# Clearing of a count table split over two engines, and a three-part split moved to TensorE and ScalarE

### What is the reference?

```python
def _gin_conv(h, src, dst, W, b, num_nodes):
    agg = jax.ops.segment_sum(h[src], dst, num_segments=num_nodes)
    return jax.nn.relu((h + agg) @ W + b)
...
x = _layernorm(x + _L0_gnn_ref(x, edge_index, L0_gnn_W1, L0_gnn_b1, L0_gnn_W2, L0_gnn_b2), axis=-1)
```

### What does the change do?

GpSimd clears rows 0 to 11 of the table, ScalarE rows 12 to 24 by copying a zero, in three places of its program. The array of zeros is made first on VectorE. The products x W1 are multiplied at the start of counting instead of in preparation, into PSUM banks 4 to 7, which counting doesn't use. ScalarE rounds them to the first bf16 part ahead of unit 0; TensorE takes this part off in place with a matrix of -1/512 on the diagonal ahead of unit 1, ScalarE rounds the second part, and the same follows for the third part at unit 3. GpSimd keeps one small memset. The transposed nodes wait in the memory of another array.

```diff
--- before.py
+++ after.py
@@ -228,22 +228,23 @@
     o_b += UT * 128
     wide = NB * UL * UT // 2
     is_col = [mem[:, o_b + i * wide:o_b + (i + 1) * wide].bitcast(BF16).rearrange("p (j c) -> p j c", j=UT) for i in range(2)]
-    pairs_t = mem[:, o_b:o_b + 13 * NP]
-    sel4, shift, first_row = (mem[:, o_b + 13 * NP + i * P:o_b + 13 * NP + (i + 1) * P] for i in range(3))
-    o_b += max(2 * wide, 13 * NP + 3 * P)
+    pairs_t = ebias[:, :, :].rearrange("p t h -> p (t h)")[:, 0:13 * NP]
+    sel4, shift, first_row = (mem[:, o_b + i * P:o_b + (i + 1) * P] for i in range(3))
+    o_b += 2 * wide
+    minus_s = mem[0:NP, o_b:o_b + 63].bitcast(BF16)
+    o_b += 63
     lastp, iota3, kcol, kmod = (mem[:, o_b + i * 20:o_b + i * 20 + n] for i, n in enumerate((TK, UL - 1, 1, 1)))
     o_b += 80
     assert o_b <= at_fbo
     q_i, q_f, rem = (mem[:, at_x0 + i * T:at_x0 + (i + 1) * T] for i in range(3))
     q_i = q_i.bitcast(I32)
     assert 3 * T <= at_counts - at_x0
-    first_y, rest_y = hid[:, :, :], agg[:, :, :]
 
     prep_sems = [sem(f"prep_{n}") for n in (
-        "pads ident_made consts cast_d cast_s cast_t turned_d kept_d turned_s kept_s small based x_turned x_kept x_times "
+        "pads ident_made consts cast_d cast_s cast_t turned_d kept_d turned_s kept_s small based x_turned x_kept "
         "nv_turned nv_kept").split()]
     (pads, ident_made, consts, cast_d, cast_s, cast_t, turned_d, kept_d, turned_s, kept_s, small, based, x_turned, x_kept,
-     x_times, nv_turned, nv_kept) = prep_sems
+     nv_turned, nv_kept) = prep_sems
     in_dst, in_src, in_x, in_nv, in_typ = (sem(f"in_{n}") for n in "dst src x nv typ".split())
 
     def load_tiles(eng, to, flat, w, s):
@@ -252,6 +253,8 @@
         eng.wait_ge(pads, 1)
         eng.dma_start(to[0:fr, fk, :], flat[fk * P * c:full * c].rearrange("(r c) -> r c", c=c)).then_inc(s, 16)
         eng.dma_start(to[fr:fr + 1, fk, 0:rest * w], flat[full * c:E * w].rearrange("(r c) -> r c", r=1)).then_inc(s, 16)
+
+    count_rows = counts_flat.rearrange("p (a n) -> p a n", a=NB)
 
     with nc.Block() as block:
         @block.sync
@@ -272,11 +275,12 @@
             pool.iota(kcol, [[0, 1]], base=0, channel_multiplier=1, allow_small_or_imprecise_dtypes=True).then_inc(consts, 1)
             pool.iota(iota_l[:, :], [[1, UL]], base=0, channel_multiplier=0, allow_small_or_imprecise_dtypes=True)
             pool.iota(icols, [[1, NB * UL]], base=0, channel_multiplier=0)
-            for a0 in range(0, NB * CW // 4, CW // 2):
-                pool.memset(counts_flat[:, a0:min(a0 + CW // 2, NB * CW // 4)], 0.0)
+            for a in range(0, 12):
+                pool.memset(count_rows[:, a, :], 0.0)
 
         @block.vector
         def _(v):
+            v.memset(zeros[:, :], 0.0)
             v.memset(dst_raw[:, TK - 1, :], N)
             v.memset(src_raw[:, TK - 1, :], 0)
             v.memset(typ_raw[:, TK - 1, :], 0)
@@ -284,7 +288,6 @@
             v.memset(pair_w1, 0.0).then_inc(pads, 1)
             for w in (pair_w2, pair_z, *pair_f, pair_fo):
                 v.memset(w, 0.0)
-            v.memset(zeros[:, :], 0.0)
             v.memset(shift, 0.0)
             v.memset(ones1[:, :], 1.0)
             dve(v, v.memset(first_row, 0.0))
@@ -294,6 +297,7 @@
                           ident[:, :].rearrange("p (a b) -> p a b", b=UT)[:, :, 0:1].to_broadcast([P, P // UT, UT]))
             v.tensor_copy(shift.rearrange("p (a b) -> p a b", b=UT)[:, :, 1:UT],
                           ident[:, :].rearrange("p (a b) -> p a b", b=UT)[:, :, 0:UT - 1])
+            v.tensor_scalar(minus_s[:, 0:NP], ident[0:NP, 0:NP], -1.0 / ONE, None, ALU.mult)
             v.wait_ge(consts, 1)
             dve(v, v.tensor_scalar(kmod, kcol, 64.0, -64.0, ALU.is_ge, ALU.mult))
             dve(v, v.tensor_tensor(kcol, kcol, kmod, ALU.add))
@@ -351,12 +355,6 @@
             pe.wait_ge(kept_s, 1)
             nv2 = nv_rows.rearrange("p k (c d) -> p k d c", d=2)
             turn_rows(lambda k: nv2[:, k, 0, :], (2, 3), nv_turned)
-            pe.wait_ge(x_kept, 1)
-            for q in range(12):
-                pe.matmul(bank[(6, 7, 0)[q // 4]][0:NP, (q % 4) * P:(q % 4 + 1) * P], pairs_t[:, q * NP:(q + 1) * NP],
-                          pair_w1, start=True, stop=True)
-            pe.matmul(bank[1][0:NP, 0:D], pairs_t[0:D, 12 * NP:13 * NP], pair_w1[0:D, 0:D], start=True, stop=True
-                      ).then_inc(x_times, 1)
             pe.wait_ge(nv_kept, 1)
             turn_rows(lambda k: nv2[:, k, 1, :], (2, 3), nv_turned)
             pe.wait_ge(nv_kept, 2)
@@ -372,6 +370,11 @@
             load_tiles(act, src_raw, src, 1, in_src)
             load_tiles(act, typ_raw, edge_type_4, 1, in_typ)
             act.dma_start(eb_b[:, :], edge_bias.rearrange("k h -> (k h)").partition_broadcast(P)).then_inc(in_typ, 16)
+            def clear(a0, a1):
+                for a in range(a0, a1):
+                    act.copy(count_rows[:, a, :], zeros[0:NP, 0:1].to_broadcast([NP, CW // 4]))
+
+            clear(12, 17)
             act.wait_ge(turned_d, 1)
             keep_rows(dst_f, (0, 1)).then_inc(kept_d, 1)
             act.wait_ge(in_typ, 64)
@@ -379,17 +382,14 @@
             act.wait_ge(small, 1)
             act.copy(base_r, bank[5][:, 0:TK])
             act.copy(last_r, bank[5][:, 8:8 + TK])
+            clear(17, 20)
             act.wait_ge(x_turned, 1)
             for c in range(3):
                 act.copy(pairs_t[:, c * 4 * NP:(c + 1) * 4 * NP], bank[(6, 7, 0)[c]][:, 0:4 * NP])
             act.copy(pairs_t[0:D, 12 * NP:13 * NP], bank[1][0:D, 0:NP]).then_inc(x_kept, 1)
+            clear(20, 25)
             act.wait_ge(nv_turned, 1)
             keep_rows(nvec[:, :, 0], (2, 3)).then_inc(nv_kept, 1)
-            act.wait_ge(x_times, 1)
-            for c in range(4):
-                m = min(8, NB - 8 * c)
-                act.activation(first_y[:, 8 * c:8 * c + m, :], bank[(6, 7, 0, 1)[c]][0:NP, 0:m * D].rearrange("p (b d) -> p b d", d=D),
-                               ACT.Copy, scale=ONE)
             act.wait_ge(nv_turned, 2)
             keep_rows(nvec[:, :, 1], (2, 3)).then_inc(nv_kept, 1)
             act.wait_ge(nv_turned, 3)
@@ -1101,6 +1101,14 @@
                 step(Group(i, o))
 
     spread, counted, kept_u, added_u = sem("spread"), sem("counted"), sem("kept_u"), sem("added_u")
+    y_ready, y_kept = sem("y_ready"), sem("y_kept")
+
+    def y_banks():
+
+        for c in range(4):
+            m = min(8, NB - 8 * c)
+            yield bank[4 + c][0:NP, 0:m * D], slice(8 * c, 8 * c + m)
+
     with nc.Block() as block:
         @block.vector
         def _(v):
@@ -1135,7 +1143,21 @@
 
         @block.tensor
         def _(pe):
+            def less(k):
+                pe.wait_ge(y_kept, k + 1)
+                for y, b in y_banks():
+                    mm = pe.matmul(y, minus_s[:, 0:NP], xb0[:, b, k * D:(k + 1) * D], start=False, stop=True, skip_group_check=True)
+                mm.then_inc(y_ready, 1)
+
+            for q in range(12):
+                pe.matmul(bank[4 + q // 4][0:NP, (q % 4) * P:(q % 4 + 1) * P], pairs_t[:, q * NP:(q + 1) * NP],
+                          pair_w1, start=(q % 4 == 0), stop=True, skip_group_check=True)
+            pe.matmul(bank[7][0:NP, 0:D], pairs_t[0:D, 12 * NP:13 * NP], pair_w1[0:D, 0:D], start=True, stop=True,
+                      skip_group_check=True).then_inc(y_ready, 1)
+
             def step(u):
+                if isinstance(u.n, int) and u.n in (1, 3):
+                    less(u.n // 2)
                 pe.wait_ge(spread, done(u))
                 prior(pe, kept_u, u, 4)
                 for j in range(UT):
@@ -1150,23 +1172,22 @@
 
         @block.gpsimd
         def _(pool):
-            def then(ins):
-                pool_done.by(ins)
-                pool_done.all(pool)
-
-            x0 = [xb0[:, :, k * D:(k + 1) * D] for k in range(3)]
             pool.memset(xb0[:, :, 3 * D:3 * D + 1], ONE)
-            then(pool.tensor_copy(x0[0], first_y))
-            then(pool.tensor_tensor(rest_y, first_y, x0[0], ALU.subtract))
-            then(pool.tensor_copy(x0[1], rest_y))
-            pool.tensor_tensor(x0[2], rest_y, x0[1], ALU.subtract)
 
         @block.scalar
         def _(act):
             firsts = []
 
+            def part(k):
+                act.wait_ge(y_ready, k + 1)
+                for y, b in y_banks():
+                    ins = act.activation(xb0[:, b, k * D:(k + 1) * D], y.rearrange("p (b d) -> p b d", d=D), ACT.Copy, scale=ONE)
+                ins.then_inc(y_kept, 1)
+
             def step(u):
                 first = firsts[u.o]
+                if isinstance(u.n, int) and u.n in (0, 1, 3):
+                    part((u.n + 1) // 2)
                 act.wait_ge(counted, done(u))
                 prior(act, kept_u, u, 1)
                 prior(act, added_u, u, 4)
```

### What did one profiled run look like?

How to read it: one execution, slowest core, us unless ns; L and a number is a source line. 1 busy time by engine, 2 the same in 40 slices (tenths; PEclk the granted TensorE clock), 3 DMA queues, 4 the chain that set the end, 5 groups by cost and what they waited for, 6 DMA issues and landing times. The chain is left out here.

```text
span 2931.5 us, 50336 instructions
## 1 busy us (share of the span) xinstructions
PE 1908.2 (65%) x13146; PEld 1537.4 (52%) x13242; DVE 1649.7 (56%) x3945; ACT 1466.1 (50%) x5977; POOL 1555.6 (53%) x1612
## 2 busy tenths in 40 slices
PE   4666689984888887777878755255555555555552
PEld 2222269973666666666656654244444444444442
DVE  8999966683444544445444443355555555555534
ACT  2333310023656665666666520366666666666660
POOL 3000000015777777777777700577777777777740
PEclk9999999995878989989898875555555555555555
DMA  2000000014555555555555510222222222222210
GB/s 50 1 0 0 0 9 1 2 50 124 141 140 143 141 143 142 144 143 144 142 143 144 138 34 20 76 71 69 68 71 68 68 70 68 69 70 68 68 39 12
DMA packets 157107, 226.54 MB, mean 77 GB/s; under 512 B 79654, under 2 KB 118597, under 8 KB 157013
## 3 DMA queue, kind: packets, MB, share of 16 engines
q0 software_dynamic: 62720, 180.33, 22.3%
q1 hardware_dynamic: 92525, 44.28, 5.5%
q10 hardware_dynamic: 1768, 0.81, 0.1%
HBM read 215.83 MB, written 9.43 MB: 77 GB/s over the span
## 5 line engine op out<-in xcount | busy, mean ns | idle before, releaser
L2520 POOL DMA_INDIRECT mem<-rows_d,src_i x784 | 768.2, 980 | 255.6 <-issue 237.9
L2520 POOL DMA_INDIRECT mem<-kv_d,src_i x784 | 741.2, 945 | 297.6 <-issue 238.7
L3023 ACT ACTIVATE mem<-mem 128x16 f32<-128x16 f32 x3136 | 632.7, 293 | 3.2
L2742 ACT ACTIVATE mem<-psum,ab 128x512 f32<-128x512 f32 x294 | 201.6, 686 | 400.2 <-PE psum L2689 248.6
L2760 ACT ACTIVATE mem<-mem 128x64 f32<-128x64 f32 x1568 | 383.7, 336 | 0.0
L3004 PE MATMUL psum<-ident,mem 8*128 8x8 f32 x784 | 183.4, 359 | 271.8 <-DVE mem L2941 271.8
L3004 PEld LDWEIGHTS psum<-ident,mem 8*128 8x128 f32 x784 | 174.0, 323 | 298.2 <-DVE mem L2941 298.2
L2714 PEld LDWEIGHTS psum<-mem 128*128 128x128 f32 x1568 | 276.5, 209 | 94.4 <-issue 87.3
L2607 DVE TENSOR_REDUCE mem<-mem 128x8 f32<-128x512 f32 x98 | 67.4, 688 | 420.4 <-ACT mem L2747 420.4
L1142 PE MATMUL psum<-mem 128*125 128x500 bf16 x784 | 209.2, 390 | 144.7 <-DVE mem L1129 121.8
L2689 PE MATMUL psum<-mem,abd 128*128 128x512 f32 x392 | 241.9, 702 | 85.0 <-ACT mem L2742 85.0
(11 more groups left out here) (333 smaller groups left out, 3101.5 us busy)
## 6 DMA issues: line engine op xcount, KB each, us to landing
mem<-rel_d SPq DMA_DIRECT2D x392, 64.0 KB
mem<-rows_d,src_i POOLq DMA_INDIRECT x784
mem<-kv_d,src_i POOLq DMA_INDIRECT x784
win<-split_d SPq DMA_DIRECT2D x392, 7.5 KB
mem<-flag_d SPq DMA_DIRECT2D x196, 8.0 KB
rows_d<-agg SPq DMA_DIRECT2D x3, 627.0 KB
rows_d<-hid SPq DMA_DIRECT2D x3, 627.0 KB
mem<-rows_d SPq DMA_DIRECT2D x1, 1562.5 KB
```

The costliest lines, as they stand in the source:

```text
L2520: pool.indirect_dma_start(self.rows[u][:, j, 0:self.width], None, self.tab, bass.IndirectOffsetOnAxis(ap=src_i[:, c:c + 1], axis=0)).then_ ...
L2742: act.activation(to, bank[src_bank][:, :], ACT.Relu, bias=ab[:, i:i + 1]).then_inc(out, 1)
L3023: ins = act.activation(out[:, j, c], r[:, j, D + h * HD:D + (h + 1) * HD], ACT.Copy, scale=out[:, j, D + h:D + h + 1])
```

### How long did it take before?

| | us |
|---|---|
| median of 3 (lowest to highest) | 2932.83 (2932.39 to 2936.35) |
| the profiled execution: time, span | 2934.47, 2931.5 |
| granted TensorE clock over the span | 0.748 of full |
| first unit of counting begins on VectorE | 37.85 |
| last comparison of counting begins | 387.54 |
| two first-column additions in the steady state, at | 376.37 and 378.11 |
| VectorE busy between 200 and 300 | 100.00 |
| ScalarE busy between 200 and 300 | 37.93 |
| TensorE busy between 200 and 300 | 60.43 |

### Faster or slower?

The edit hardly moved the run time (-0.34%).

| | before | after |
|---|---|---|
| median us of 9 (lowest to highest) | 2936.35 (2932.39 to 2943.47) | 2926.78 (2923.48 to 2931.92) |
| ratio, 95% interval | | 0.9966 (0.9953 to 0.9978) |
| span of the first trace | 2931.5 | 2924.6 |
| preparation's last copy ends | 36.74 | 31.38 |
| first unit of counting begins | 37.85 | 32.49 |

The kernel became faster by 0.34% (0.22 to 0.47), 10.0 us of 2936.35 by the ratio. In the first trace of each kernel 5.36 us are gained in preparation, 5.52 more up to unit 4, and 11.03 us in all at the end of counting, where the first clear of the next stage begins. A second trace of the kernel after has 9.7 us there; it is shown further down.

The account below looks back on a forecast made before the run. VectorE was taken as held by GpSimd, with ScalarE setting preparation's end and VectorE the pace from unit 4; 2932.8 - 6.3 (preparation) - 6.5 (counting) = 2920.0 us, with 8 chances in 10 between 2915 and 2925.5.

Parts of the forecast that it names:

- Preparation: 6.3 us were forecast: Preparation: VectorE free near 11 us instead of 19.2, its chain 8 us earlier; ScalarE ends near 30.5 us, 6.3 us gained.
- ScalarE's chain and not VectorE's would set the end: Preparation: ScalarE sets the stage's end (36.74 us before) and gets 13 clears at some 0.85 us each.
- The eight late clears: Preparation, ScalarE: eight of its 13 clears lie behind the first turned indices, 6.8 us; the other five fit into idle time.
- Counting: 6.5 us were forecast: Counting's first units: four comparisons take 1.12 us instead of 9.57; unit 4's first-column addition comes earlier, gain 6.5 us.
- The order of the waits: Counting: TensorE starts with the products, VectorE runs at most two units ahead of it, from unit 4 VectorE sets the pace.
- the products, 3.3 us: Start of counting: TensorE begins with the products, taken at 3.3 us.
- The forecast of 9.0 us: Counting: unit 4's first-column addition comes 9.0 us after VectorE's first comparison, where it was 15.5 us before.
- 2.0 us for each part that ScalarE rounds: Counting: ScalarE copies three parts of 2.0 us each, chained with TensorE's subtractions of 0.9 us each.
- The sum: 2920.0 us were forecast: Whole kernel: 2932.8 - 6.3 - 6.5 = 2920.0 us, with 8 chances in 10 between 2915 and 2925.5.
- the kernel would be faster by over 0.2%: Whole kernel: faster by over 0.2% with chance 0.91; within 0.2% 0.06, slower 0.03.
- That nothing later does other work: Stages after counting's first units: from unit 4 VectorE sets the pace again and no later work changes.
- The way to a slower kernel that the prediction feared: After counting: a 2.4 GHz stretch granted 1.2 GHz for 20 us more ends near 2939 us; slower has chance 0.03.

Follow-up runs that it names:

- the clearing alone: Against the kernel before, only the clears are split, 12 rows by GpSimd and 13 by ScalarE; products and their split stay as before; ratio 0.9977, 6.8 us.
- the split alone: Against the kernel before, only the products' three-part split moves to TensorE and ScalarE; GpSimd clears all 25 rows; ratio 0.9967, 9.7 us.

### Why was the prediction partly wrong?

**The main cause of the measured gain.** VectorE stood still behind GpSimd in two places, and the change took most of GpSimd's work away there. In preparation VectorE's two small copies ended with GpSimd's clears, at 19.3 us; with 12 rows left to GpSimd they end with its clears again, at 10.8 us. In counting's first unit four comparisons took 9.57 us, until GpSimd's split was done; without it they take 1.12 us. With the clearing alone the comparisons kept their 9.57 us and the ratio was 0.9977; with the split alone the copies kept their 15.9 us and it was 0.9967; with both it is 0.9966, 10.0 us. Each ratio is good to about 0.0013 either way, so these times show a gain for each part, but not that both gain more than the split alone. That the clearing adds to it is seen in the traces: at counting's end the split alone had gained 8.1 us, both together 11.0 in one trace and 9.7 in another. The Trainium skill, in "SBUF — State Buffer", section "Who interferes with whom", says that a VectorE instruction in a mode that uses both port pairs and a GpSimd instruction exclude each other, and names copies, casts and tensor_scalar as able to enter such a mode. The traces agree: copies and tensor_scalar took 7.3 to 15.9 us and ended with GpSimd's work, while VectorE's memsets of 128x128 beside GpSimd's clears kept their 0.17 us, and a two-input comparison that began just ahead of GpSimd's cast kept its 0.69 us.

**Preparation: 6.3 us were forecast, 5.36 came.** That ScalarE's chain and not VectorE's would set the end was right (VectorE ended at 24.3 us, ScalarE at 31.38). The eight late clears cost 6.2 us instead of the 6.8 taken for them. The step that failed: TensorE's turns (its runs of seven transposes) between ScalarE's copies were taken at the 1.0 us or so that they had before. They took 1.77 and 1.75 us, at 1.2 GHz (granted clock 0.50 from 26 to 32 us, where it was 1.00 before). With 40 needless transposes in TensorE's waits the clock was 1.00 from 26 to 32 us and the turns took 0.99 and 0.98 us. The clears and the turns account for the difference (6.3 + 0.6 - 1.5 = 5.4). The prediction looked at TensorE's clock for the later stages only.

Why the clock was low there is told by what TensorE did before: it waited. In the first trace it waited 4.50 us behind ScalarE's last clears, and the clock fell toward the end of that wait, between 25 and 26 us. But in a second trace of the same kernel it was 0.50 from 22 us on, after a wait of 1.83 us for an input transfer, ahead of those clears, and with the split alone, where ScalarE clears nothing, it fell near 32 us after waits of 1.73 and 1.00 us. So the wait behind the clears isn't needed for it: the changed kernel leaves TensorE several waits, and which of them costs the clock in a given run stays open.

**Counting: 6.5 us were forecast, 5.52 came.** The order of the waits was right: VectorE waits for TensorE's products and no longer for GpSimd, and from unit 4 on it sets the pace again. The term that was mis-sized is the products, 3.3 us by the rows of before. They took 4.75 us in one trace and 6.05 in another of the same kernel, for the same reason, 4.91 with the split alone, and 3.22 with the needless transposes. Unit 4's first-column addition stood 9.99, 11.30, 10.15 and 8.46 us behind counting's start in these four: 5.24 or 5.25 us behind the end of the products each time (9.99 - 4.75, 11.30 - 6.05, 10.15 - 4.91, 8.46 - 3.22). So the length of the products alone made the difference, and it followed TensorE's clock (granted 0.70, 0.50, 0.50 and 1.00 from 32 to 38 us). The forecast of 9.0 us had 5.7 behind the products, with 2.0 us for each part that ScalarE rounds; it took 1.69. This error of 0.5 us hid, by luck, a part of the 1.45 us by which the products took longer than forecast. The Trainium skill, in "TensorE: Matmul & The Clock Gate", Part 1, has TensorE at 1.2 GHz when it was idle and at 2.4 GHz once it has been busy for some time. The first trace of the changed kernel agrees: after a wait of 4.5 us the granted clock was 0.50, and it came back to 1.00 in counting.

**The sum: 2920.0 us were forecast, 2926.78 were measured, outside the range of 2915 to 2925.5.** Of these 6.8 us, 3.5 come from the starting value: the prediction subtracted from 2932.83 us, the median of three runs, and over nine, these three among them, the kernel before had 2936.35 (2940.56 and 2942.12 in later jobs). 1.8 us are the two steps above (12.8 forecast, 11.0 at the end of counting in the first trace; in the second, with 9.7, they are 3.1). The last 1.5 us are within the scatter of the later stages, and within the ratio's interval (6.5 to 13.8 us gained). That the kernel would be faster by over 0.2% held (0.34%).

**That nothing later does other work** held for the program. The length of the later stages varies, though: three traces of the kernel before have 2484.4, 2489.8 and 2490.5 us from the first clear behind counting to VectorE's last big product, two of the changed kernel 2490.0 and 2490.2. Compared with the first trace of before alone, the change seems to lose 4 us behind counting (spans 2931.5 and 2924.6); against the second (2935.8) it keeps all 11. The way to a slower kernel that the prediction feared, a worse clock in a later stage, is not seen for the change itself. In the kernels with one part alone, and in the one with the needless transposes, the same stretch was 2492.8 to 2497.5 us in one trace each; whether their edits have a part in that stays open.

### What carries over to other kernels?

A small copy or tensor_scalar on VectorE that takes many times its usual length and ends with GpSimd's work is likely held by it, as here; take the bulk away from GpSimd, and the gain ends where the next engine's chain does. When work is moved out of a stage, look at whether TensorE now waits there: what followed cost up to 1.9 times as much here (6.05 us against 3.22), so price it at both clock levels. Two parts that shorten the same stage don't add up (in the traces 7.1 and 8.1 us gave 11.0 or 9.7), and a forecast of half a per cent should start from a wider set of times than three.

### What did the runs show of the hardware?

- VectorE's instruction was held through all of GpSimd's operations, not through one of them. Twelve or thirteen clears of 0.7 to 1.4 us in a row held one copy for 7.3 or 15.9 us, and in counting four operations with short gaps between them held one group of comparisons for 9.57 us.
- ScalarE clears a row of 787 words on 125 partitions by copying one zero in 0.77 us (3.84 us for five), about what GpSimd takes (8.39 us for twelve, 0.70 each), and VectorE's operations beside it kept their lengths of before (0.57 and 0.97 us).
- The same kernel had its products done in 4.75 us in one trace and in 6.05 in another, with the instructions of ScalarE and VectorE ahead of them in place to within 0.05 us: the granted clock from 32 to 38 us was 0.70 in one and 0.50 in the other. TensorE had differed before: an input transfer let it begin a run of transposes at 20.36 us in one and at 20.98 in the other, and the clock fell from 1.00 to 0.50 between 25 and 26 us in one, between 21 and 22 in the other.
